# Scores by quarters of the array, bulk loads on ScalarE's queue, folds by pair of heads, last down chunk stacked

## The edit

- Scores: four 64x64 matmuls of 64 columns take the place of one of 128x128 with 128 columns, one for each half of the rows and of the output partitions. Each bank now holds the even or the odd head of two batches, and the maxima, shifts and exponentials follow.
- Bulk loads of the gated layer, of w_kc_kv and of Wo are issued on ScalarE's queue. `ffn_loaded` is now three semaphores.
- Folds of `a_w` go by pair of heads, each matmul with 192 columns, in two pairs of banks; the split of a pair is one large and two small operations on ScalarE and on VectorE.
- First tile: kv rotation, next norm, gated-layer weights and the first latent products stand at other units.
- The last down chunk has 64 rows of weights; they are loaded twice, and VectorE writes the low part of its activations below the high part (`low_rest`), so that one matmul on 128 rows takes the place of two on 64.

The diff, cut to its core:

```diff
@@ -170,12 +170,14 @@
 
 
 
-        bank = [psum(f"bank{n}") for n in range(5)]
-        f_bank = [bank[0], bank[1], bank[1], bank[2], bank[3], bank[1]]
+        fold_banks = [psum("bank01", 2 * 512), psum("bank34", 2 * 512)]
+        bank = [fold_banks[0][:, 0:512], fold_banks[0][:, 512:1024], psum("bank2"),
+                fold_banks[1][:, 0:512], fold_banks[1][:, 512:1024]]
+        f_bank = [bank[0], bank[1], bank[1], bank[2], bank[3], bank[0]]
         s_bank = [bank[2], bank[3], bank[4], bank[0]]
-        p_bank = [bank[4], bank[0], bank[3], bank[0]]
-        c_bank = [bank[2], bank[4], bank[1], bank[2]]
-        o_bank = [bank[3], bank[4]]
+        p_bank = [bank[1], bank[4], bank[3], bank[4]]
+        c_bank = [bank[2], bank[1], bank[0], bank[3]]
+        o_bank = [bank[2], bank[4]]
...
         ffn_parts = [(gu_in[:, k, half * HID:(half + 1) * HID], gu_w[:, :, k, half * HID:(half + 1) * HID])
                      for k in range(KX) for half in range(2)]
         ffn_parts += [(down_in[:, j0:j1, :], down_w[:, :, j0:j1, :]) for j0, j1 in ((0, 3), (3, HFULL))]
-        ffn_parts += [(down_in[0:HREST, HFULL, :], down_w[0:HREST, :, HFULL, :])]
+        ffn_parts += [(down_in[:, HFULL, :], down_w[:, :, HFULL, :])]
 
         block = stack.enter_context(nc.Block())
...
-            if kind == 0:
-                return a_w[:, part, :, g, 0].rearrange("p k a n -> p k (a n)")
-            return a_w[:, part, kind - 1, g, 1:QC].rearrange("p q c n -> p q (c n)")
+        def a_long(p, part):
+            return a_w[:, part, :, p // 2, 1 + p % 2].rearrange("p k c n -> p k (c n)")
...
+        def folded(p, k):
+            return fold_banks[p % 2][:, k * 512:k * 512 + QW]
+        def folded_long(p):
+            return fold_banks[p % 2][:].rearrange("p (k n) -> p k n", k=KX)[:, :, 0:2 * P]
+        def folded_mixed(p, k):
+            return folded(p, k)[:, 2 * P:QW].rearrange("p (e a r) -> p e a r", e=2, a=2)
 
         def rotated(n):
@@ -349,18 +368,8 @@
                 if p == 1:
                     sp.dma_start(wkr_in[:], w_kr_t).then_inc(qk_loaded, 16)
                     sp.dma_start(wqr_in[:], w_qr_t).then_inc(qk_loaded, 16)
...
-            sp.dma_start(down_in[0:HREST, HFULL, :], down_t[HFULL * P:HID, :]).then_inc(ffn_loaded, 16)
...
-            def load_wo(g):
-                hs = slice(4 * g, 4 * g + 4)
-                sp.wait_ge(a_folded, QC * (g + 1))
-                sp.dma_start(wo_in[:, hs, :], wo_t.rearrange("(h k) c -> k h c", k=K)[:, hs, :]).then_inc(wo_loaded[g], 16)
 
@@ -395,8 +402,6 @@
                     sp.dma_start(xres[:], x_tiles[t - 1]).then_inc(xres_loaded, 16)
                 if queries:
                     for g in range(1, GROUPS):
-                        if peeled(t, 0):
-                            load_wo(g)
...
-                act.wait_ge(max_ready, TB * u + b + 1)
+            def exp(u, b, groups=range(2 * BLK)):
+                if groups[0] == 0:
+                    act.wait_ge(max_ready, TB * u + 2 * (b // 2) + 2)
                 if b == 0 and peeled(u, 0):
                     act.wait_ge(w_checked, len(ffn_parts))
-                for g in range(2 * BLK):
+                for g in groups:
                     cols = slice(g * S, (g + 1) * S)
-                    last = act.activation(prob[:, b, cols], s_bank[b][:, cols], ACT.Exp, bias=rowmax[:, b, g:g + 1],
-                                          accum_out=rowsum[:, b, g:g + 1])
+                    at = b % 2 * TILE + g // 2 * S
...
+                                          bias=rowmax[:, b, g:g + 1], accum_out=rowsum[:, b, g:g + 1])
+                if groups[-1] == 2 * BLK - 1:
+                    last.then_inc(exp_done, 1)
+            def exp_even(u, half):
+                act.wait_ge(max_ready, TB * u + 2 * half + 1)
...
 
-            def high_a(step):
-                act.wait_ge(a_folded, step + 1)
-                act.activation(a_part(step, HI), a_bank[step % QC][:].rearrange("p (k n) -> p k n", k=2),
-                               ACT.Copy).then_inc(a_hi, 1)
...
+                act.activation(a_long(p, HI), folded_long(p), ACT.Copy)
+                for k in range(KX):
+                    last = act.activation(a_mixed(p, k, HI), folded_mixed(p, k), ACT.Copy)
+                last.then_inc(a_hi, 1)
 
             def copy_m(c):
...
-                        if n < QC * (GROUPS - 1):
-                            high_a(n + QC)
+                        if n < 9 and n % 3 < 2:
+                            high_a(2 * (n // 3) + 2 + n % 3)
                         if n < QC:
                             copy_m(n)
-                        if 4 <= n < 4 + len(ffn_parts):
-                            high_ffn(n - 4)
-                        if n >= 6:
-                            check_ffn(n - 6)
+                        if n in (1, 2, 4, 7):
+                            load_wo((1, 2, 4, 7).index(n))
+                        if 3 <= n < 3 + len(ffn_parts):
+                            high_ffn(n - 3)
+                        if n in (4, 7, 10):
+                            copy_latent(t, n // QC - 1)
...
-                high_a(step)
+            high_a(1)
             act.dma_start(sg[:], s_gate).then_inc(scales_loaded, 16)
             act.dma_start(su[:], s_up).then_inc(scales_loaded, 16)
             act.dma_start(sd[:], s_down).then_inc(scales_loaded, 16)
+            for k in range(KX):
+                act.dma_start(gu_in[:, k, :], gate_up_t[k * P:(k + 1) * P, :]).then_inc(ffn_loaded[k], 16)
+            act.dma_start(down_in[:, 0:HFULL, :],
+                          down_t[0:HFULL * P, :].rearrange("(j p) c -> p j c", p=P)).then_inc(ffn_loaded[KX], 16)
+            for half in range(2):
+                act.dma_start(down_in[half * HREST:(half + 1) * HREST, HFULL, :],
+                             down_t[HFULL * P:HID, :]).then_inc(ffn_loaded[KX], 16)
+            act.dma_start(wkv_in[:], w_kc_kv.rearrange("h k d -> k h d")).then_inc(wkv_loaded, 16)
             first_steps(body)
             other_steps(act, body, last)
...
-            def maxima(u, b):
-                dve.wait_ge(sc_done, TB * u + b + 1)
-                dve.tensor_reduce(rowmax[:, b, :], groups(s_bank[b][:]), AX_X, ALU.max,
+            def maxima(u, c):
+                dve.wait_ge(sc_done, 2 * u + c // 2 + 1)
+                dve.tensor_reduce(rowmax[:, 2 * (c // 2):2 * (c // 2) + 2, c % 2::2],
+                                  s_bank[c][:].rearrange("p (b g l) -> p b g l", b=2, l=S), AX_X, ALU.max,
                                   negate=True).then_inc(max_ready, 1)
...
 
+            def low_rest(v):
+                dve.wait_ge(hid_hi, HC * v + HC)
+                dve.tensor_tensor(hid[HREST:2 * HREST, HI, HFULL, :], tanh_g[0:HREST, HFULL % 3, :],
+                                  hid[0:HREST, HI, HFULL, :].bitcast(F32), ALU.subtract).then_inc(hid_stacked, 1)
             def scale_down(u, s, last=False):
                 n = SUBS * u + s + 1
...
         def _(pe):
-            def fold_a(step, pairs=(0, 1)):
-                g, kind = step // QC, step % QC
-                if step >= QC:
-                    pe.wait_ge(a_split, step - QC + 1)
-                for p in pairs:
-                    pe.wait_ge(wq_loaded[2 * g + p], 32)
+            def fold_a(p):
+                pe.wait_ge(wq_loaded[p], 32)
+                if p >= 2:
+                    pe.wait_ge(a_split, p - 1)
+                for k in range(KX):
+                    out = folded(p, k).rearrange("p (x e n) -> p x e n", x=QC, e=2)
                     for e in range(2):
-                        h = 4 * g + 2 * p + e
-                        if kind == 0:
-                            for k in range(KX):
-                                out = a_bank[0][:, k * TILE:(k + 1) * TILE].rearrange("p (a n) -> p a n", a=2)
-                                mm = pe.matmul(out[:, :, (2 * p + e) * RB:(2 * p + e + 1) * RB],
-                                               wq_in[:, h, k * P:(k + 1) * P],
-                                               wkcq_in[:, h, 2 * DC:DCQ].rearrange("p (a r) -> p a r", a=2),
-                                               start=True, stop=True)
-                        else:
-                            k = kind - 1
-                            out = a_bank[kind][:, p * TILE:(p + 1) * TILE].rearrange("p (c n) -> p c n", c=2)
...
-                                           start=True, stop=True)
-                if 1 in pairs:
-                    mm.then_inc(a_folded, 1)
+                        h = 2 * p + e
+                        mm = pe.matmul(out[:, :, e, :], wq_in[:, h, k * P:(k + 1) * P],
+                                       wkcq_in[:, h, :].rearrange("p (x n) -> p x n", x=QC), start=True, stop=True)
+                mm.then_inc(a_folded, 1)
...
                     pe.wait_ge(wkv_loaded, 16)
-                    pe.wait_ge(a_split, QC * (GROUPS - 1) + 1)
-                if g == 1:
```

(136 more changed lines are left out.)

130 lines of the change are left out of this document (69 added, 61 removed).

## The program it belongs to

```python
# x: (32, 64, 256)  ctx: (32, 64, 64)  H=16 heads, K=128, D_C=64, D_CQ=192, R=64, HID=704, all float32
h = layernorm(x)
q_big = einsum('bshk,hkq->bshq', (h @ Wq.T).reshape(B, S, H, K), w_kc_q)
q_big = rope(q_big); kv_r = rope(ctx)
q_r = einsum('bshq,hqr->bhsr', q_big, W_qr)
k_r = einsum('bld,hdr->bhlr', kv_r, W_kr)
attn = softmax(einsum('bhsr,bhlr->bhsl', q_r, k_r))
ctx_c = einsum('bhsl,bld->bhsd', attn, kv_r)
x = x + (einsum('bhsd,hkd->bhsk', ctx_c, w_kc_kv) -> (B, S, H*K)) @ Wo.T
g, u = [einsum('bsd,hd->bsh', layernorm(x), (wq - 128) * scale) for gate, up]
out = x + einsum('bsh,dh->bsd', silu(g) * u, (wq_down - 128) * s_down)
```

## Where the time went without the edit

| | |
|---|---|
| median of 3 runs | 446.62 us (444.45 to 449.55) |
| the profiled execution | 443.96 us, span 442.1 us |
| busy: PE / PE weight loads | 409.5 us (93%) / 364.4 us (82%) |
| busy: DVE / ACT / POOL | 293.1 us (66%) / 206.8 us (47%) / 227.9 us (52%) |
| chain that ended last | PE 78%, ACT 6%, DVE 6%, issue 4% |
| moved by DMA | 26.09 MB |

### Profiler output for the unedited kernel

One profiled execution on the slowest core, in us unless ns is written; L12 is line 12 of the kernel. 1 busy time (PEld: TensorE's weight loads), 2 busy tenths in 40 slices (PEclk: granted clock), 3 DMA queues, 4 the chain that ended last, 5 costly groups with the idle time before them and its releaser, 6 DMA issues.

```text
span 442.1 us, 10801 instructions
## 1 busy us (share of the span) xinstructions
PE 409.5 (93%) x3841; PEld 364.4 (82%) x3841; DVE 293.1 (66%) x641; ACT 206.8 (47%) x762; POOL 227.9 (52%) x232
## 2 busy tenths in 40 slices
PE   4967977999999999999999999999999999998885
PEld 4966856888898989888988899898988898887784
DVE  2515595568777857777776776775777777566554
ACT  1313863832395038612674149503861266418514
POOL 1212766743486348645573358534864567344425
PEclk9996999999999999999999999999999999999899
DMA  8972322100211012001300021002200120001000
GB/s 289 360 193 77 76 65 61 53 25 25 70 41 27 23 51 68 27 15 33 92 24 24 24 80 50 24 24 60 62 26 16 40 62 25 24 25 49 1 25 27
DMA packets 34012, 26.09 MB, mean 59 GB/s; under 512 B 12032, under 2 KB 33344, under 8 KB 33984
## 3 DMA queue, kind: packets, MB, share of 16 engines
q1 hardware_dynamic: 33120, 25.25, 19.7%
q10 hardware_dynamic: 864, 0.47, 0.4%
HBM read 15.21 MB, written 2.10 MB: 39 GB/s over the span
## 4 chain that ended last, share of the span: by engine, by line
PE 78%; ACT 6%; DVE 6%; issue 4%; POOL 2%; DMA 1%; SPq 1%; POOLq 0%; DVEq 0%; ACTq 0%
PE q_lat L1081 26%; PE q_lat L1100 10%; PE bank L1162 10%; PE bank L1190 9%; PE bank L1125 6%; PE bank L1202 4%; PE bank L1153 3%; PE bank L1138 2%; ACT prob_t L553 2%; PE bank L1023 2%; PE bank L1016 2%; ACT ctx_t L558 1%; POOL q_long L439 1%; PE bank L1170 1%; ACT prob L543 1%
## 5 line engine op out<-in xcount | busy, mean ns | idle before, releaser
L1081 PE MATMUL q_lat<-xt,a_w 128*128 128x256 f32 x1152 | 158.0, 286 | 3.7 <-ACT latent L527 1.6
L1081 PEld LDWEIGHTS q_lat<-xt,a_w 128*128 128x128 f32 x1152 | 143.0, 189 | 7.1 <-issue 3.7
L439 POOL TENSOR_TENSOR q_long<-q_long,qsin 128x512 f32<-128x512 f32 x64 | 82.9, 1296 | 89.9 <-DVE qsin L771 89.6
L543 ACT ACTIVATE prob<-bank,rowmax 128x64 f32<-128x64 f32 x240 | 71.9, 365 | 5.1 <-DVE rowmax L799 5.1
L527 ACT ACTIVATE latent<-q_lat 128x512 f32<-128x512 f32 x32 | 19.1, 598 | 100.0 <-PE q_lat L1100 99.9
L771 DVE TENSOR_TENSOR qsin<-q_lat,ropeq 128x512 f32<-128x512 f32 x96 | 65.3, 681 | 0.0
L439 POOL TENSOR_TENSOR q_mixed<-q_mixed,qsin 128x512 f32<-128x512 f32 x32 | 41.2, 1287 | 44.4 <-DVE qsin L771 44.3
L770 DVE TENSOR_TENSOR q_long<-q_lat,ropeq 128x512 f32<-128x512 f32 x64 | 44.1, 688 | 27.2 <-PE q_lat L1081 25.7
L543 ACT ACTIVATION_READ_ACCUMULATOR prob<-bank,rowmax 128x1 f32 x240 | 60.5, 260 | 0.0
L1190 PE MATMUL bank<-x2t,gu_w 128*128 128x256 f32 x312 | 47.5, 295 | 4.0 <-DVE x2t L848 2.0
L1162 PEld LDWEIGHTS bank<-n_w,ctx_t 128*128 128x128 f32 x384 | 46.4, 189 | 3.1 <-issue 3.1
(11 more groups left out here) (101 smaller groups left out, 549.3 us busy)
## 6 DMA issues: line engine op xcount, KB each, us to landing
q_short<-q_mixed SPq DMA_DIRECT2D x256, 32.0 KB, 1.9
xn<-in_x SPq DMA_DIRECT2D x8, 256.0 KB, 3.0
wq_in<-in_wq SPq DMA_DIRECT2D x8, 256.0 KB, 6.7
wq_in<-in_wo_t SPq DMA_DIRECT2D x4, 512.0 KB, 3.9
xres<-in_x SPq DMA_DIRECT2D x8, 256.0 KB, 2.9
out_y<-y SPq DMA_DIRECT2D x16, 128.0 KB, 1.8
wkcq_in<-in_w_kc_q SPq DMA_DIRECT2D x8, 192.0 KB, 6.9
gu_in<-in_gate_up_t SPq DMA_DIRECT2D x1, 1408.0 KB, 10.6
```

The lines of the kernel that those rows point to most:

```text
L439: pool.tensor_tensor(q, q, qsin[:, n % 2, :], ALU.add).then_inc(q_summed, 1)
L543: last = act.activation(prob[:, b, cols], s_bank[b][:, cols], ACT.Exp, bias=rowmax[:, b, g:g + 1], accum_out=rowsum[:, b, g:g + 1])
L1081: mm = pe.matmul(q_ps[n % 2][:, half * TILE:(half + 1) * TILE], a_w[:, ws, k, g, kind, half, :], xt[:, xs, k, :], start=(i == 0), stop=(i ...
```

## A guess before measuring

The prediction took TensorE to set the end where most of the change acts, idle under one per cent from 200 to 300 us. Its terms: 446.6 - 9 - 2.2 + 1 - 0.5 = 436 us, range 429 to 443.

## On the chip

Run time went down by 3.0%.

| | before | after |
|---|---|---|
| median | 446.5 us (444.45 to 449.55) | 433.13 us (431.76 to 434.54) |
| the profiled execution | 443.96 us | 432.2 us |

The kernel before was timed again beside the changed one, hence 446.5. The ratio is 0.9695, with a 95% interval from 0.9628 to 0.9763: 13.4 us less. Predicted were 436 us.

The account below looks back on a forecast made before the run.

Parts of the forecast that it names:

- half a microsecond less in the last tile: Last tile, with its short waits: 0.5 us less.
- the down term: Down products: the stacked chunk saves one matmul of 0.135 us in each of 16 products, 2.2 us less.
- The first tile, forecast at 9 us: First 75 us: vanished wait, spread VectorE work and cheaper folds together give 9 us, after new waits on two bank pairs.
- The large wait of TensorE for the moved short queries: First tile, 30 to 40 us: about 6 us idle before the first latent product, which should vanish.
- the wrong reason: First tile: the sync engine issued the moves late, standing before the output-weight load until the third fold step.
- The 4 us between 55 and 70 us: First tile: 4 us of idle TensorE while VectorE was busy 14.6 of 15 us, work the reorder spreads out.
- 14 and 11: Folds in the first tile: 128 records become 64 of 192 columns, so 14 us become 11.
- Its estimate of 0.17 us a record of 192 columns: Folds: a 192-column record takes an estimated 0.17 us, against 0.11 for one of 128 columns.
- The scores, forecast at plus 1 us: Scores of eight tiles: 28.5 us become 29.5 with 1024 small matmuls, counted as plus 1 us.
- an estimated 0.029 us: Scores: estimated time of each small matmul on four quarters at once, 29.5 us for 1024.
- The 0.034 us that the forecast began from: Scores: time of the nearest row, 64x64 with 64 columns on two quarters, which would give 35 us.
- The forecast's rival: Scores plus 6.5 us, gate-up waits in six steady tiles plus 9, first tile gives 4: 455 us; over 1% slower 0.05.

## Review

### Why the prediction came out near, and which of its terms were off

The forecast was 436 us (429 to 443), from 9 us less in the first tile, 2.2 us less in the down products, 1 us more in the scores and half a microsecond less in the last tile. The time fell from 446.5 to 433.13 us, inside the range, but the terms did not: two were far off and offset each other.

**The main cause** of the gain is the last down chunk, whose low part is now stacked below its high part, so that one matmul on 128 rows does the work of two on 64: half of the gain. With that chunk alone back on 64 rows the kernel took 439.84 us, 6.7 more. It saves in two ways. One matmul fewer a product: with the stacked matmul issued twice a product took 0.12 us more, and the kernel 435.15 us, 2.0 more. And no change of shape: with the last two of twelve matmuls on 64 rows in place of 128, a product took 1.82 us for 1.54 and the kernel 439.84 us for 435.15. A third one on 64 rows added only 0.12 us to a product, so the 0.28 us are paid once, for leaving 128 rows and coming back. The Trainium skill, "TensorEngine Tiling (Array Packing)", section "Key Properties", says that changing the tiling mode, as opposed to the tile, drains the engine. The traces agree in that the change costs time, 0.28 us a product; a drain as such stands in no row.

**Where the down term failed.** The forecast took 0.135 us, the mean over all twelve matmuls of a product, as the price of the one that goes, and so 2.2 us. It had no term for the change of shape. The row of the 64-row form stood in the trace of before: 6.4 us for 26, 0.246 each, about the 0.12 us of a matmul and half of the 0.28. The term was mis-sized by three: 6.7 us.

**The first tile, forecast at 9 us,** gave 5.2 up to the first scores, and 4.4 by the end of the second tile. The large wait of TensorE for the moved short queries went, as forecast: 0.85 us ahead of the first latent product where it had been 6.76. But the forecast named the wrong reason for it. It said that the sync engine stood before the output-weight load, until the third fold step. In the trace of before that step ended at 12.2 us, the data of the moves was ready at 17.1, and this is the sync queue:

```profile
16.41 9.07 SPq L379 DMA_DIRECT2D kv_in<-in_ctx_kv  x1
...
27.51 0.47 SPq L363 DMA_DIRECT2D wq_in<-in_wo_t  x1
```

The issue of a small load stood for 9.07 us behind the bulk loads; the output-weight load that came later took 0.47 us, and the moves left at 28.0. With the bulk gone from that queue the same issue takes 0.74 us. By this trace it was the bulk loads, moved in the same step, that had to go; no run moved them alone. With both kinds of load put back on the sync queue the moves left at 27.1 us in place of 19.45, TensorE stood for 3.36 us ahead of the latent product in place of 0.85, and the kernel took 437.11 us, 4.0 more, of which its trace shows 2.2 in the first tile.

The size was off in four places. The moves, though issued from 19.45 us and not from 28.0, landed 7.25 us after the last issue and not 1.89, while the loads were still running: that of w_kc_kv was issued at 15.95 us and took 15.4 to land. The 4 us between 55 and 70 us, which the reorder was to win by spreading VectorE's work, did not come: VectorE's busy time there fell from 14.64 to 8.41 us, and TensorE's idle time went from 4.08 to 4.52. Small new waits took the place of the large one:

```profile
14.00 2.68 PE L1122 MATMUL q_lat<-xt,a_w 128*128 128x256 f32 x12 [2.24 <-DVE a_w L922]
...
35.11 1.67 PE L1122 MATMUL q_lat<-xt,a_w 128*128 128x256 f32 x12 [0.80 <-ACT latent L529]
37.81 1.68 PE L1122 MATMUL q_lat<-xt,a_w 128*128 128x256 f32 x12 [1.03 <-DVE a_w L922]
```

In TensorE's timeline of the changed kernel these are query units of the first tile, with the idle time ahead of each in brackets: 2.24 us for the split of the second pair of folds, 0.80 for the latent copy, 1.03 for a split. And the loss of clock only moved. Before, TensorE's granted clock fell during the wait of 6.76 us and was 0.50 from 36 to 40 us (the lower of its two levels, 1.2 GHz), and the matmuls there took 2.1 us longer than the same ones later. Now it is 0.55 from 14 to 17 us, behind the idle 2.24, and costs 1.6.

By the listed waits up to the first scores, TensorE stood idle for 10.6 us after its first fold and for 12.3 before: only 1.7 less. The other 3.4 us are shorter work, the folds above all: from start to next start they add up to 17.0 us before and 13.3 now, where the forecast had 14 and 11. Its estimate of 0.17 us a record of 192 columns was near (1.39 us for eight in a stretch at full clock).

**The scores, forecast at plus 1 us,** gave minus 0.8 to 1.2 us alone on the kernel before (445.19 us for 446.0, ratio 0.9973, 0.9948 to 0.9998). The failed step is "an estimated 0.029 us" a record: the 1024 small matmuls took 18.6 us, 0.018 each, and start 0.017 us apart on the mean. The nearest row had two quarters at work and four did twice as much. The starts of single records show it: on two quarters they come in pairs, on four in groups of four, 0.006 to 0.007 us apart within a group, and pair and group alike come every 0.058 us. The 0.034 us that the forecast began from also held 0.15 us lost at the two ends of each stretch of 32. The Trainium skill, "TensorE: Matmul & The Clock Gate", section "Wait — 56ns, not 53.3ns?", has about 25 ns as the least distance of two starts; on four quarters the trace shows 17 ns on the mean, and the measurement decides.

**What took most of the scores' gain back** is a new wait. A tile's stream of scores became 1.16 us shorter, less 0.16 in the query units behind it; a wait of 0.36 us went as well, and one of 0.94 us came, ahead of the transposes of the third batch. It came with the scores alone, so nothing else in the change made it. Moving those transposes later left the kernel at 433.22 us: the wait turned up at the next latent product with 0.80 us. ScalarE is busy for 12.72 of 13.00 us there; its exponentials and tanh, and VectorE's gate behind them, set the pace of that stretch. Part of the wait may be the new layout's: the exponentials now need the maxima of two banks, and ScalarE stands for 0.78 us before the first of them, where it stood for 0.18. No run took that alone. The forecast's rival had a wait of 1.5 us in each of six tiles, at gate-up, for two blocks of exponentials. No steady tile shows a wait at gate-up for exponentials; the 0.94 us stand elsewhere, and the scores with their waits still gained.

**The sum, by runs:** down 6.7, loads 4.0, scores 0.8 to 1.2 make 11.5 to 11.9 of 13.4 us. The remaining 1.5 to 1.9 us, for folds and the order of the first tile together, are only the rest of a subtraction of medians that each scatter by one to two microseconds, and were not taken alone. That the forecast came within 3 us is in part luck: its first tile was about 4 us too large, its down term 4.5 us too small and its scores had the wrong sign.

### What to carry to other kernels

Cost a matmul by the row of its own shape, and count how often the shape changes: where a stream on 128 rows is broken by a few on 64, the break costs more (0.28 us here) than a matmul (0.12). Filling up an odd chunk, here with the low part of the same data below the high part, removes both. Small products can gain on four quarters of the array with two banks (2.18 us a tile for 3.34 here). But once TensorE gets faster in one stretch, look which engine is next to full there before the gain is counted, since moving the wait gave nothing back. When a queue issues late, read its own timeline: a short issue that lasts 9 us names what stands in front of it better than the program's waits do.

### What the runs showed that was not expected

- Going from 128 to 64 rows and back costs 0.28 us a product, about a third each ahead of the first 64-row matmul, ahead of the second and on the way back; a further matmul on 64 rows costs 0.12 us, no more than one on 128.
- 64x64 matmuls of 64 columns on four quarters start 0.017 us apart on the mean, those on two quarters 0.034 us; in both cases one group, of four or of two, comes every 0.058 us. That the number of quarters makes the difference is read from these two streams; no run changed it alone.
- The last tile's time differs from run to run, and the granted clock with it: from its first latent product to the end it took 44.7 us in the changed kernel's profiled run and 49.6 in that with the chunk on 64 rows. In the latter the granted clock was 0.81 to 0.87 from 405 us to the end, in the former 1.00 from 411 us on, and the four down products of this stretch account for only some 1.6 us of the difference. Where medians differ by 2 us or less, read them with the period of a tile, which repeats within 0.1 us from tile to tile.
